# Graph network kernel: message sums kept in an on-chip ring, their scatters partly moved into the transformer stage

### What is the reference?

```python
messages = (probs[:, :, None] * v[tgt]).reshape(scores.shape[0], -1)
out = jnp.zeros_like(x).at[src].add(messages)      # sums by source node
out = out @ Wo + bo
x = x + out
x_norm2 = _layernorm(x, g2, be2)
ffn_out = jax.nn.relu(x_norm2 @ W1 + b1) @ W2 + b2
return x + ffn_out
# around it: x = layernorm(x2 + layer3(x2)); layer 4 then takes x[src] for each edge
```

### What does the change do?

The summed and projected messages go into a ring of 34 groups that outlives the message stage. In that stage GpSimd scatters 16 groups, one after every third gather; the other 34 are scattered at the start of the transformer stage, ahead of the edge fetches. How many groups each node block needs is counted from the sorted ids; ScalarE loads that count per block, waits for so many arrivals and releases the block's msum load. The tensor rest is no longer made, stored and loaded: the transformer makes x2+b2 on VectorE and adds x2+msum to it. The tile xm is gone; x2+msum overwrites msum. The attention scores' buffer is released earlier.

```diff
--- before.py
+++ after.py
+class Late:
+    def __init__(self, k, st, tag, ring, order, dest):
+        self.k, self.ring, self.early, self.order, self.dest = k, ring, EG - ring, order, dest
+        self.sent = k.sb(st, tag + "_sent", [P, ring, GT, D])
+        self.blocks = k.sb(st, tag + "_blocks", [1, EG], I32)
+        self.needs = k.sb(st, tag + "_needs", [1, NG + 1], I32)
...
+    def count(self, dve):
...
+        c.link(v.tensor_scalar(self.block_of[:, 1, :], self.block_of[:, 0, :], 10, None, ALU.arith_shift_right))
+        c.link(v.tensor_scalar(self.blocks[:, :], self.block_of[:, 1, :], 1, NG + 1, ALU.add, ALU.min))
...
+        c.link(v.tensor_reduce(self.below[:, :], self.reached[:, :, :], AX.X, ALU.add))
+        c.link(v.tensor_scalar(self.needs[:, :], self.below[:, :], 1.0, float(EG), ALU.add, ALU.min))
...
+    def scatter(self, pool, g):
+        k = self.k
+        if g >= SS:
+            pool.wait_ge(k.scattered[g % SS], self.stored(g - SS))
+        for j in range(GT):
+            t = g * GT + j
+            pool.indirect_dma_start(
+                out=self.dest, out_offset=bass.IndirectOffsetOnAxis(ap=self.order.last_idx[:, t:t + 1], axis=0),
+                in_=self.sent[:, g % self.ring, j, :], in_offset=None, bounds_check=N - 1, oob_is_err=False)\
+                .then_inc(k.scattered[g % SS], 16)
+
+    def scatter_rest(self, pool, arrived):
+        def arrive(g):
+            pool.wait_ge(self.k.scattered[g % SS], self.stored(g))
+            pool.sem_inc(arrived, 1)
+
+        for g in range(self.early):
+            arrive(g)
+        for g in range(self.early, EG):
+            self.scatter(pool, g)
+            if g >= self.early + 2:
+                arrive(g - 2)
+        for g in range(EG - 2, EG):
+            arrive(g)
+
+MR = 34
+MQ = 3
 def message_sum_phase(k, order, table, dest, project, bias, beside, late):
-        sent = k.sb(st, "msg_sent", [P, SS, GT, D])
...
-                pipeline(EG, (gather, 0), (scatter, 3))
-                for g in range(EG - SS, EG):
-                    pool.wait_ge(put[g % SS], stored(g))
+                for g in range(EG):
+                    gather(g)
+                    if g % MQ == 0 and 0 < g <= MQ * late.early:
+                        scatter(g // MQ - 1)
...
-                    if g >= SS:
-                        act.wait_ge(put[g % SS], stored(g - SS))
-                    nc.scalar.activation(sent[:, g % SS, :, :], pp[g % 2][:, :, :], ACT.Copy)\
+                    if g >= MR:
+                        act.wait_ge(k.scattered[(g - MR) % SS], late.stored(g - MR))
+                    nc.scalar.activation(late.sent[:, g % MR, :, :], pp[g % 2][:, :, :], ACT.Copy)\
...
 class SecondInput:
-        self.vector_stages = (self.negate, 2), (self.add, 1), (self.double, 3)
+        self.vector_stages = (self.negate, 2), (self.add, 1)
...
-        sp.wait_ge(s["rest_made"], n + 1)
-        sp.dma_start(node_rows(self.k.rest, n, tail(n)), self.rest[0:tail(n), u, :, :]).then_inc(s[f"rest_put{u}"], 16)
...
-        dve.scalar_tensor_tensor(self.rest[0:p, u, :, :], self.x2[0:p, u, :, :], 2.0,
-                                 self.b2[0:p, :].unsqueeze(1).broadcast_to([p, NJ, D]), ALU.mult,
-                                 ALU.add).then_inc(s["rest_made"], 1)
...
 def transformer_phase(k, by_src, late):
-        xm, xn, x3in, x3 = (sb(x, [P, 2, NJ, D]) for x in ("xm", "xn", "x3in", "x3"))
+        xn, x3in, x3 = (sb(x, [P, 2, NJ, D]) for x in ("xn", "x3in", "x3"))
...
-                    for tile, table, what, free in ((x2, k.x2, "x2", "xm_made"), (msum, k.msum, "msum", "rest_made"),
-                                                    (rest, k.rest, "rest", "x3_added")):
...
+                    if n >= TL:
+                        sp.wait_ge(s["xm_made"], n - TL + 1)
+                    sp.dma_start(x2[0:p, u, :, :], node_rows(k.x2, n, p)).then_inc(s[f"x2_in{u}"], 16)
+                    if n >= TL:
+                        sp.wait_ge(s["normed"], n - TL + 1)
+                        sp.wait_ge(s["rest_made"], n - TL + 1)
+                    sp.wait_ge(s["ready"], n + 1)
+                    sp.dma_start(msum[0:p, u, :, :], node_rows(k.msum, n, p)).then_inc(s[f"msum_in{u}"], 16)
...
             def _(pool):
+                late.scatter_rest(pool, s["arrived"])
                 pool.wait_ge(s["indexed"], 1)
...
                 def first(n):
                     u, q, p = n % 2, n % TL, tail(n)
                     dve.wait_ge(s[f"x2_in{q}"], nth(n))
+                    v.tensor_tensor(rest[0:p, q, :, :], x2[0:p, q, :, :],
+                                    k.b2[0:p, :].unsqueeze(1).broadcast_to([p, NJ, D]), ALU.add).then_inc(s["lifted"], 1)
                     dve.wait_ge(s[f"msum_in{q}"], nth(n))
-                    v.tensor_tensor(xm[0:p, u, :, :], x2[0:p, q, :, :], msum[0:p, q, :, :],
+                    v.tensor_tensor(msum[0:p, q, :, :], x2[0:p, q, :, :], msum[0:p, q, :, :],
                                     ALU.add).then_inc(s["xm_made"], 1)
-                    dve.wait_ge(s[f"rest_in{q}"], nth(n))
+                    dve.wait_ge(s["lifted"], n + 1)
+                    dve.wait_ge(s["xm_made"], n + 1)
                     v.tensor_tensor(rest[0:p, q, :, :], rest[0:p, q, :, :], msum[0:p, q, :, :],
                                     ALU.add).then_inc(s["rest_made"], 1)
...
             @block.scalar
             def _(act):
+                def ready(n):
+                    if n <= NG:
+                        groups = act.value_load(late.needs[0:1, n:n + 1], min_val=1, max_val=EG)
+                        paced(act, k, s["arrived"], groups)
+                        act.sem_inc(s["ready"], 1)
+
+                for n in range(TL):
+                    ready(n)
...
-                pipeline(NG + 1, (back, 2), (front, 1), (finish, 4), (root(1), 3), (root(0), 0))
+                pipeline(NG + 1, (lambda n: ready(n + TL), 0), (back, 2), (front, 1), (finish, 4), (root(1), 3), (root(0), 0))
```

More of the change, by code:

```diff
@@ L646, in pair_masks, with begin, load, stored @@
     return ins
-def message_sum_phase(k, order, table, dest, project, bias, beside):
+class Late:
[4 more added lines that the diff above has]
+        self.needs = k.sb(st, tag + "_needs", [1, NG + 1], I32)
+    def begin(self, st, tag):
+        k = self.k
+        self.last_id = k.sb(st, tag + "_last_id", [1, EG])
+        self.block_of = k.sb(st, tag + "_block_of", [1, 2, EG], I32)
+        self.block_f = k.sb(st, tag + "_block_f", [1, EG])
+        self.reached = k.sb(st, tag + "_reached", [1, NG + 1, EG])
+        self.below = k.sb(st, tag + "_below", [1, NG + 1])
+        self.last_in, self.step = k.sem(st, tag + "_last_in"), k.sem(st, tag + "_need_step")
+        self.sems = [self.last_in, self.step]
+        self.first = list(k.scatter_base)
+        for u in range(SS):
+            k.scatter_base[u] += (EG + SS - 1 - u) // SS * 16 * GT
+    def load(self, sp):
+        ends = self.order.id_row[0:EP].rearrange("(r g e) -> r g e", r=1, e=GT * P)[:, :, GT * P - 1]
+        sp.dma_start(self.last_id[:, :], ends, allow_slow_non_contiguous=True).then_inc(self.last_in, 16)
+    def count(self, dve):
+        v, c = self.k.nc.vector, Chain(dve, self.step, 7)
+        c.begin(0)
+        dve.wait_ge(self.last_in, 16)
+        c.link(v.tensor_copy(self.block_of[:, 0, :], self.last_id[:, :]))
+        c.link(v.tensor_scalar(self.block_of[:, 1, :], self.block_of[:, 0, :], 10, None, ALU.arith_shift_right))
+        c.link(v.tensor_scalar(self.blocks[:, :], self.block_of[:, 1, :], 1, NG + 1, ALU.add, ALU.min))
+        c.link(v.tensor_copy(self.block_f[:, :], self.block_of[:, 1, :]))
+        c.link(v.tensor_tensor(self.reached[:, :, :],
+                               self.k.iota_high[0:1, 0:NG + 1].unsqueeze(2).broadcast_to([1, NG + 1, EG]),
+                               self.block_f[:, :].unsqueeze(1).broadcast_to([1, NG + 1, EG]), ALU.is_ge))
+        c.link(v.tensor_reduce(self.below[:, :], self.reached[:, :, :], AX.X, ALU.add))
+        c.link(v.tensor_scalar(self.needs[:, :], self.below[:, :], 1.0, float(EG), ALU.add, ALU.min))
+        c.end()
+    def stored(self, g):
+        return self.first[g % SS] + (g // SS + 1) * 16 * GT
+    def scatter(self, pool, g):
+        k = self.k
+        if g >= SS:
[18 more added lines that the diff above has]
+            arrive(g)
@@ L651, in message_sum_phase @@
+MR = 34
+MQ = 3
+def message_sum_phase(k, order, table, dest, project, bias, beside, late):
     nc = k.nc
@@ L664, in message_sum_phase @@
         s = {x: k.sem(st, "msg_" + x) for x in names}
-        got, put = k.gathered, k.scattered
-        in0, out0 = list(k.gather_base), list(k.scatter_base)
+        got = k.gathered
+        in0 = list(k.gather_base)
         for u in range(SS):
             k.gather_base[u] += (EG + SS - 1 - u) // SS * 16 * GT
-            k.scatter_base[u] += (EG + SS - 1 - u) // SS * 16 * GT
+        late.begin(st, "msg")
         def landed(g):
```

(67 more changed lines are left out.)

### Where does the old version spend its time?

How to read it: one execution, slowest core, us unless ns; L and a number is a source line. 1 busy time by engine, 2 the same in 40 slices (tenths; PEclk the granted TensorE clock), 3 DMA queues, 4 the chain that set the end, 5 groups by cost and what they waited for, 6 DMA issues and landing times. The chain is left out here.

```text
span 5967.4 us, 70027 instructions
## 1 busy us (share of the span) xinstructions
PE 3527.0 (59%) x19808; PEld 2717.4 (46%) x19808; DVE 3844.7 (64%) x11203; ACT 2300.9 (39%) x5320; POOL 3031.0 (51%) x2733
## 2 busy tenths in 40 slices
PE   5677766267712466631455644444799993775443
PEld 1344445267611255531355542333577772664443
DVE  9666568379835466621465566666678882666998
ACT  0233330068810255521122222333466662334776
POOL 8666557625567422376655516776155555552000
PEclk9898887689955688965677776766899996997666
DMA  4455559479857777621455427777356653775554
GB/s 181 125 150 153 151 146 331 143 227 310 273 163 265 254 244 248 229 84 55 122 188 194 149 52 212 241 245 226 143 204 212 211 209 99 235 244 196 208 209 160
DMA packets 698336, 1147.11 MB, mean 192 GB/s; under 512 B 110368, under 2 KB 453459, under 8 KB 691702
## 3 DMA queue, kind: packets, MB, share of 16 engines
q1 hardware_dynamic: 594752, 959.48, 48.6%
q0 software_dynamic: 103200, 183.16, 10.5%
HBM read 689.93 MB, written 464.79 MB: 194 GB/s over the span
## 5 line engine op out<-in xcount | busy, mean ns | idle before, releaser
L2378 POOL DMA_INDIRECT sc_rows<-layer,node_idx x400 | 385.1, 963 | 264.3 <-DVE sc_xin L2393 135.6
L2252 PE MATMUL ro_end<-vals,end_mask 128*2 128x128 f32 x1600 | 243.0, 317 | 388.4 <-DVE vals L2116 243.2
L778 PE MATMUL msg_acc<-msg_pair,msg_vals 128*128 128x512 f32 (+3 forms) x400 | 210.2, 699 | 310.8 <-issue 147.5
L2903 POOL DMA_INDIRECT tf_edge_x<-y,tf_src_idx x200 | 198.0, 990 | 382.9 <-SPq L2879 334.2
L208 POOL DMA_INDIRECT x_src<-in_x_dram,node_idx x200 | 329.7, 1649 | 81.6 <-issue 60.7
L3049 PE MATMUL tf_o_ps<-pre_w,tf_hidden 128*128 128x128 f32 (+1 forms) x3136 | 362.2, 276 | 5.8 <-issue 5.2
L2252 PEld LDWEIGHTS ro_end<-vals,end_mask 128*2 128x2 f32 x1600 | 148.3, 96 | 474.0 <-DVE vals L2116 252.0
L3037 PE MATMUL tf_h_ps<-tf_x_t,pre_w 128*128 128x512 f32 x784 | 350.2, 600 | 19.1 <-ACT tf_hidden L2997 18.0
L3049 PEld LDWEIGHTS tf_o_ps<-pre_w,tf_hidden 128*128 128x128 f32 (+1 forms) x3136 | 356.6, 192 | 7.7 <-issue 7.6
L2278 PE MATMUL ro_acc<-vals,ro_mask 128*126 128x128 f32 x1600 | 240.4, 314 | 201.6 <-ACT ro_square L2210 87.0
L1611 POOL DMA_INDIRECT cap_own<-layer,w_own x200 | 204.5, 1022 | 292.2 <-SPq L1591 242.1
(11 more groups left out here) (487 smaller groups left out, 11220.1 us busy)
## 6 DMA issues: line engine op xcount, KB each, us to landing
ro_mask<-masks SPq DMA_DIRECT2D x100, 504.0 KB
layer<-zeros SPq DMA_DIRECT2D x96, 512.0 KB
si_both<-layer SPq DMA_DIRECT2D x48, 1024.0 KB
ro_far<-far SPq DMA_DIRECT2D x75, 512.0 KB
ro_both<-both SPq DMA_DIRECT2D x75, 512.0 KB
agg<-zeros SPq DMA_DIRECT2D x48, 512.0 KB
mom_x<-in_x_dram SPq DMA_DIRECT2D x48, 512.0 KB
mom_agg<-agg SPq DMA_DIRECT2D x48, 512.0 KB
```

Of the source, the lines that this page charges most:

```text
L778: mm = nc.tensor.matmul(acc[g % 3][:, i:GT, :].rearrange("p t e -> p (t e)"), vals[:, u, i, :], pair[:, u, FIRST[i]:FIRST[i] + GT - i, :]. ...
L2252: mm = nc.tensor.matmul(end_ps[0:2, j, :], k.end_mask[:, t, :], k.vals[:, t, :], start=True, stop=True, skip_group_check=True)
L2378: nc.gpsimd.indirect_dma_start(out=rows[:, g % SC, c * GT + j, :], out_offset=None, in_=k.layer1, in_offset=bass.IndirectOffsetOnAxis(ap=k ...
```

### How fast was the old version?

| What | us |
| --- | --- |
| Median of three timed runs | 5611.9 |
| Span of the profiled execution | 5967.4 |
| First gather of the message stage issued | 3597.6 |
| Last scatter of the message stage issued | 4187.6 |
| First transfer of the transformer stage issued | 4204.6 |
| First product of the transformer's first layer | 4222.7 |
| Last product of that layer starts | 4977.2 |
| Last send of edge rows issued | 5043.7 |

### Faster or slower?

The kernel now needs 2.7% less time.

The kernel takes 5468.6 us after the change (median of four runs, 5455.96 to 5472.15), 5610.9 us before: a ratio of 0.9733, 95% interval 0.9721 to 0.9744, 142 us saved.

A forecast was written before the change was run, and what follows sets the result against it. GpSimd's transfer issue was taken to bound the message stage: 600 to about 425 us, a gain of about 165 us with the tail, less 10 us allowed, times 0.95, near 147 us; hence 5465 us, range 5415 to 5525.

The forecast's parts named there:

- GpSimd as the pace: Message stage: GpSimd's 400 indirect transfers set the pace; moving 136 scatters out takes 188 us off its path.
- The step: Message stage: about 11.8 us a step before; three limits meet near 7 us, 8.3 us with waits, about 425 us in all.
- The share of rest: Message stage: VectorE loses 1.2 us of doubling a step, transfers lose 0.52 MB of stores; the transformer's missing load gives nothing.
- The transformer: Transformer: added VectorE operation hides; first edge fetch some 85 us later, but GpSimd catches up; ScalarE's added work fits its waiting.
- The correction by 0.95: Whole gain: timed runs about 6% shorter than the profiled one, so about 155 us x 0.95, near 147 us.
- the tail: Message stage: included when the gain from 600 to about 425 us was put at about 165 us; not explained further.
- a loss in the transformer: Transformer: 10 us allowed for the later start of edge fetches and the added VectorE and ScalarE work.

### Why was the prediction right, and where it was right by luck?

It gave 5465 us and a gain of 147; 5468.6 and 142 were measured. The main cause is the one it named: GpSimd's queue set the pace of the message stage, and 136 of its 400 indirect transfers left that stage. In a second trace of the kernel before, without the disturbances of the first one, the stage took 578.0 us, after the change 436.5; that is 141.5 of the 145.2 us between the two spans. The transformer stage gives 4.1 more; all other stages together are unchanged within 1 us. Moving these scatters alone, with the tensor rest (2*x2+b2) still made, stored and loaded, gave 85 us (5528.0 against 5613.1 on the same chip); the remainder came only with rest gone too.

**GpSimd as the pace: right, and shown.** With all scatters put back and only rest left out, the kernel took 5602.4 us, a ratio of 0.9979 to the kernel before. The step of the stage, one group of 512 edges, was 10.72 us against 10.77, though the transfers fell from 79 to 68% and VectorE from 72 to 62%. A queue that issues 8 transfers a step at about 1.07 + 0.3 us each needs some 11.0 us once the scatters have set in, and neither trace is far from that. The busy span of such a transfer tells of the issue, not of the data: it had a median of 968 ns while VectorE waited 160 us in all for gathers to land. The Trainium skill, Perfetto Trace Analysis, section "DMA Instruction — SWDGE (GPSIMD)", says the same of this span, that it ends when the descriptors are written and not when the data has moved; the trace agrees that the data lands later, and does not show the descriptors.

**The step: right in what meets there, too long before and after.** The prediction took 11.8 us for the step before, which is 590 us of the first trace over 50 groups. Its own 8 transfers at 1.39 us make 11.1; in that trace the scatters had also waited 35.2 us for ScalarE. It moved 188 us of issue away (136 x 1.39 makes 189), which leaves 8.0 us of such a step; the 7 us that it names fit the 264 transfers left, at 1.39 us each. GpSimd, VectorE and the transfers were to meet near 7 us of work, 8.3 us with waits, and 425 us for the stage. Measured after the change: 384.9 us from first to last gather, 7.85 us a step, with VectorE at 86.8% (6.8 us), the transfers at 86% (6.8 us) and GpSimd with 264 transfers in 50 steps at about 1.06 + 0.3 us (7.2 us). But start and end take 436.5 - 384.9 = 52 us, where the 425 held some 10 beside the steps. A shorter step and a longer end offset each other. Start and end took 50 us before the change too, so the gain lies in the steps: 10.77 to 7.85 us.

**What binds now: left open.** Another 1.22 us of VectorE work in each of the 49 blocks, its result not stored, cost 24 us, not 60; the step grew by 0.50 us, with VectorE at 93 to 95%. With that result stored as well, and loaded by the transformer, the message stage took another 18 to 32 us (478.6 and 493.3 in two traces, against 460.9), with the transfers at 88 to 96%. So work added on VectorE lengthens the stage, and so, it seems, do added transfers; which of the two, or GpSimd's own 7.2 us, sets the 7.85 us is not shown.

**The share of rest: not told apart in the prediction.** It counted rest as room on VectorE and in the transfers, and as nothing in the transformer. Making, storing and loading rest again beside the late scatters took 5528.0 us, 59 more than the changed kernel (39 to 64 by single runs), most of it in the message stage. In the transformer two pairs of traces put rest at 7 to 8 us: 838.4 against 831.0 with the late scatters, 835.1 against 827.2 without. With the scatters left where they were, removing rest saved only 14 of 5616.4. The two parts are worth 14 and about 85 us alone and 142 to 148 together: in this stage, work beside the full queue was nearly free, and cost once the queue was no longer full.

**The transformer: right that it absorbs the rest of the scatters.** The prediction let the first edge fetch start 85 us later and GpSimd catch up, and allowed 10 us of loss. The fetch started 191.3 us into the stage in place of 91.8, so 99.5 later; GpSimd's waits for stored blocks fell from 325.5 to 98.9 us; the stage took 831.0 us, 4 fewer than before. TensorE is busy 200.00 of 200 us and the granted clock there is 1.00, the upper level of 2.4 GHz, so the added VectorE operation hides, at 90% of VectorE. ScalarE's added count and wait per block found room too: it still waits 210.7 us for TensorE, against 221.0 in the second trace before.

**The correction by 0.95: wrong, and it happened to help.** The prediction took 600 us for the message stage from the profiled execution, whose span was 6% over the timed runs, worked out a gain of 155 to 165, and cut it by 5% for that excess. The excess was not spread evenly. One transfer in the first stage took 116.5 us in that trace, against 2.8 at most in a second one; the message stage was 607 us in the first and 578 in the second. So the baseline of 600 was 22 us too long and the 425 after the change 11.5 too short: 175 us of gain in the stage where 141.5 were measured. Three deductions brought it back: 10 us for the tail, 10 us for a loss in the transformer that became a gain of 4, and 8 us by the flat 5%. The sum came out near by luck; these terms did not hold.

### What carries over to other kernels?

Count the issue time of a queue, the number of transfers times the span of one and the gap behind it, against its stage before anything else. Where it filled the stage here, taking work off other engines gave 14 us. Moving transfers to a stage in which that queue waits gives at most their issue time: of some 186 us, 85 came by the move alone and 142 once other engines had been relieved as well. Value two parts of a change together and apart, since the second was worth 14 us here without the first and some 59 with it. When a trace is longer than the timed runs, look for single outliers and take the stage from a second trace rather than scale it.

### What did the hardware show beside that?

At the end of the message stage VectorE waits for a slow transfer, its last row of ids. The last two such steps in the timeline of the changed kernel (start, duration, engine, line, operation, idle before), and the last one of the kernel before:

```profile
3676.22 1.27 DVE L644 TENSOR_SCALAR msg_pair<-msg_row_b,s_id 128x512 f32<-128x512 f32 x4 [0.22 <-DVE si_norm_var L1232]
...
3694.19 1.27 DVE L644 TENSOR_SCALAR msg_pair<-msg_row_b,s_id 128x512 f32<-128x512 f32 x4 [9.03 <-DMA msg_row_b<-sorted_row]
```
```profile
3826.01 1.27 DVE L644 TENSOR_SCALAR msg_pair<-msg_row_b,s_id 128x512 f32<-128x512 f32 x4 [10.26 <-DMA msg_row_b<-sorted_row]
```

The busy share of the transfer engines, in tenths, and the rate of all transfers from 3672 to 3696 us of the changed kernel, in 40 slices of 0.6 us:

```profile
DMA  9995698752111111299111111111111111111100
GB/s 420 394 396 180 277 389 253 229 171 106 41 41 55 55 55 55 96 410 396 68 55 55 55 55 55 55 55 55 55 55 55 41 34 55 51 51 55 48 7 0
```

The load had been issued at 3674.2 us. From 3684 to 3694 us the rate stays near 55 GB/s, an eighth of the 420 seen at the start, and the share between one and two tenths. That is as much as two of the sixteen transfer engines would move, still working off what the others had finished; this reading is argued, since the view shows no single engine. The kernel before waits 10.26 us at the same place, so it is no part of the gain. The Trainium skill, DMA: Bandwidth & Descriptors, section "Latency and other measured facts", calls two of the sixteen engines, 7 and 15, usually slower; the rate here fits two laggards, but this view doesn't name them, and the page's guess at the reason isn't tested by any run here.

An order of two sums was worth 37 us. With the sum that needs the last load put ahead of the one that the normalisation needs, the kernel took 5564.9 us against 5528.0, and the transformer 886.7 against 838.4: VectorE waited 158.0 us for that load, and what stood behind it in its program waited too.
